# A mixer that projects 512 tokens a tile and adds its convolution taps from PSUM

**Trace summary.** How to read it: one execution, slowest core, us unless ns; L and a number is a source line. 1 busy time by engine, 2 the same in 40 slices (tenths; PEclk the granted TensorE clock), 3 DMA queues, 4 the chain that set the end, 5 groups by cost and what they waited for, 6 DMA issues and landing times. The chain is left out here.

```text
span 874.3 us, 15183 instructions; the slowest of 8 cores (861.2 to 874.3 us)
## 1 busy us (share of the span) xinstructions
PE 670.2 (77%) x5642; PEld 552.4 (63%) x5642; DVE 655.1 (75%) x1328; ACT 405.8 (46%) x793; POOL 329.0 (38%) x267
## 2 busy tenths in 40 slices
PE   3607788779879896978969862999599796658993
PEld 3506666567767775866757641788489675447883
DVE  0639797997988999899999945887589555836555
ACT  1406565565556574764746522434167440314220
POOL 0211346445554383662836752100055331602331
PEclk9999798888778798896988965999789786859998
DMA  8120000000000000000200014000144000000000
GB/s 242 52 73 14 1 11 7 1 11 12 13 9 3 13 12 12 9 5 12 84 11 10 11 43 160 0 1 1 45 131 145 27 1 2 0 5 1 1 1 25
DMA packets 33242, 26.57 MB, mean 30 GB/s; under 512 B 16280, under 2 KB 30104, under 8 KB 32724
## 3 DMA queue, kind: packets, MB, share of 16 engines
q1 hardware_dynamic: 28896, 21.33, 8.3%
q10 hardware_dynamic: 4272, 4.26, 1.7%
HBM read 24.27 MB, written 1.31 MB: 29 GB/s over the span
## 5 line engine op out<-in xcount | busy, mean ns | idle before, releaser
L681 POOL TENSOR_TENSOR mix_decay<-mix_decay,mix_cb 128x512 f32<-128x512 f32 x128 | 178.0, 1412 | 67.8 <-ACT mix_cb L609 36.6
L732 DVE SCALAR_TENSOR_TENSOR mix_xbc<-mix_raw,keep_conv_w,mix_xbc 128x256 f32<-128x256 f32 x288 | 179.3, 690 | 2.2 <-ACT mix_xbc L630 1.1
L71 PE MATMUL mix_ps_proj<-mix_x_hi,keep_w_hi 128*128 128x256 f32 x236 | 82.9, 351 | 31.5 <-POOL mix_x_lo L697 28.4
L602 ACT ACTIVATE mix_decay<-mix_ps_decay 128x1024 f32<-128x1024 f32 x64 | 65.8, 1028 | 55.5 <-PE mix_ps_decay L465 54.3
L71 PEld LDWEIGHTS mix_ps_proj<-mix_x_hi,keep_w_hi 128*128 128x128 f32 x236 | 51.4, 218 | 38.8 <-POOL mix_x_lo L697 28.8
L72 PE MATMUL mix_ps_proj<-mix_x_lo,keep_w_hi 128*128 128x256 f32 x236 | 72.8, 308 | 0.0
L73 PE MATMUL mix_ps_proj<-mix_x_hi,keep_w_lo 128*128 128x256 f32 x236 | 72.6, 308 | 0.0
L812 DVE TENSOR_TENSOR mix_state<-mix_state,mix_sums 64x256 f32<-64x256 f32 x64 | 46.1, 720 | 28.0 <-PE mix_ps_off L547 26.4
L422 PE MATMUL mix_ps_misc<-mix_decay,mix_x_blocks 128*32 128x128 f32 x1024 | 47.5, 310 | 13.2 <-ACT all_u L650 10.2
L72 PEld LDWEIGHTS mix_ps_proj<-mix_x_lo,keep_w_hi 128*128 128x128 f32 x236 | 51.9, 220 | 1.1
L73 PEld LDWEIGHTS mix_ps_proj<-mix_x_hi,keep_w_lo 128*128 128x128 f32 x236 | 51.5, 218 | 0.0
(11 more groups left out here) (401 smaller groups left out, 1936.5 us busy)
## 6 DMA issues: line engine op xcount, KB each, us to landing
sum_gu_raw<-w_gate_up SPq DMA_DIRECT2D x8, 512.0 KB, 4.0
steps_w_raw<-w_projT ACTq DMA_DIRECT2D x2, 1024.0 KB, 7.7
keep_xT<-xT SPq DMA_DIRECT2D x4, 512.0 KB, 15.8
mix_x_res<-x SPq DMA_DIRECT2D x16, 128.0 KB, 2.1
sum_d_raw<-w_down SPq DMA_DIRECT2D x8, 256.0 KB, 4.2
keep_mov<-parts_scratch SPq DMA_DIRECT2D x96, 8.0 KB
keep_mov<-mov_const SPq DMA_DIRECT2D x2, 752.0 KB
parts_scratch<-steps_parts SPq DMA_DIRECT2D x4, 192.0 KB, 8.1
```

Source lines behind the costliest of these rows:

```text
L71: nc.tensor.matmul(out, l_hi, r_hi, start=first, stop=False)
L602: nc.scalar.activation(decay[:, m % 2], ps_decay[:], ACT.Exp).then_inc(exp_done, 1)
L681: mm = nc.gpsimd.tensor_tensor(d4[:, t], d4[:, t], cb[:, sc % 2, g:g + 1, :].broadcast_to([P, 8, Q]), ALU.mult)
L732: nc.vector.scalar_tensor_tensor(to, raw[:, j, 3 - k:3 - k + GROUP], conv_w[:, j, 3 - k:4 - k], to, ALU.mult, ALU.add).then_inc(taps, 1)
```

**Timings so far.**

| | before |
|---|---|
| median of 3 runs (lowest to highest) | 876.77 us (873.73 to 910.92) |
| the profiled execution, span of its slowest core | 874.3 us |
| busy over the span: PE, DVE, ACT, POOL | 670.2, 655.1, 405.8, 329.0 us |
| from 200 to 300 us: PE, DVE, ACT, POOL busy | 87.09, 85.95, 58.06, 50.47 us |
| from 300 to 400 us: PE, DVE, ACT, POOL busy | 81.53, 94.16, 61.68, 53.61 us |
| granted TensorE clock, 200 to 300 and 300 to 400 us | 0.79 and 0.91 of full |

**Reference program.**

```python
xBCzA = jnp.einsum('bld,ed->ble', input_, in_proj_w)      # 2048 tokens x 2112 columns, 256 deep
xBC, z, A_log = xBCzA[..., :1536], xBCzA[..., 1536:2048], xBCzA[..., 2048:]
y = conv_general_dilated(xt, conv1d_weight, (1,), [(3, 0)], ...)   # 4 causal taps along the tokens, each channel by itself
xBC = silu(y + conv1d_bias)
x, Bm, Cm = xBC[..., :512], xBC[..., 512:1024], xBC[..., 1024:]
dt = softplus(A_log)
y_ssm = ssd_chunk_scan(x, -dt, Bm, Cm, 128)               # 64 heads of 8, state 64, chunks of 128 tokens
yf = y_ssm + D * x / dt
out = (yf * silu(z + z_bias)) @ out_proj_w.T
```

**Change tried.**

- A projection tile is one channel tile of 128 by 512 tokens, in one of two PSUM banks that take turns; `ps_diag` has one bank, and the transposed y goes to `ps_off`.
- `raw` and its halo are gone. ScalarE writes the last tap with the bias to `xbc`; VectorE adds the other three straight from PSUM into columns shifted by one, two and three. Three spill columns behind the 512 are added to the next group's first three.
- Projection runs 17 units ahead. The decay operands `mov` and `stat` are held in two halves of a chunk, where before two whole chunks were held.
- The first two groups of x are split in the steps phase; later ones are loaded again. The reciprocal of dt is taken chunk by chunk. The first half of a chunk's diagonal is added at the start of its third unit.

```diff
-GROUP = 256
+GROUP = 512
+SPILL = 3
+WIDTH = GROUP + 4
...
+            for g in range(2):
+                nc.scalar.activation(keep["x_hi"][:, g], xT[:, :, g * N:(g + 1) * N], ACT.Copy).then_inc(x_hi_ready, 1)
...
-        raw = b.sb("raw", [P, CONV, 3 + GROUP])
-        xbc = b.sb("xbc", [P, 2, CONV, GROUP])
+        x_in = b.sb("x_in", [P, KD, GROUP])
+        xbc = b.sb("xbc", [P, 2, CONV, WIDTH])
+        d_over_dt = b.sb("d_over_dt", [P, 2, H])
         gate = b.sb("gate", [P, 2, 4, GROUP])
...
-        ps_diag = b.ps("ps_diag", [P, 2, 512])
+        ps_diag = b.ps("ps_diag", [P, 512])
...
+        y_turn = ps_off[:].rearrange("t h p -> t (h p)")
+        LEAD = 17
...
+            for n in range(-LEAD, UNITS + 8):
+                body(n // 16, n % 16)
...
+                        for half in range(2):
+
+                            wait(sp, decay_done, 4 * (c - 1) + 2 * half + 2 if c else 0)
+                            src = scratch["parts"][c:c + 1, 32 * half:32 * half + 32]
+                            for part in range(3):
+                                rows = src[:, :, part, :]
+                                for blk in range(2):
...
+                    if tile >= 2 and (tile - 2) % 16 < CONV:
+                        pe.wait_ge(conv_read, CONV * ((tile - 2) // 16) + (tile - 2) % 16 + 1)
+                    if tile >= 2 and (tile - 2) % 16 >= CONV:
+                        pe.wait_ge(gate_read, 4 * ((tile - 2) // 16) + (tile - 2) % 16 - CONV + 1)
+                    to_proj = ps_proj[:, tile % 2]
+                    cols = slice(j * P, (j + 1) * P)
+                    for k in range(KD):
+                        mm = product3(nc, to_proj, w_hi[:, k, cols], w_lo[:, k, cols],
+                                      x_hi[:, g % 2, k, :], x_lo[:, g % 2, k, :], k == 0, k == KD - 1)
+                    mm.then_inc(proj_done, 1)
...
+                        pe.wait_ge(off_read, min(c + 1, CHUNKS))
+                        for k in range(4):
+                            mm = nc.tensor.transpose(y_turn[:, k * P:(k + 1) * P],
+                                                     y[:, (q - 1) % 2].rearrange("t h p -> t (h p)")[:, k * P:(k + 1) * P], ident[:])
...
+                    if s % 2 == 0:
+                        wait(pe, assembled, 8 * c + 2 * s)
+                    pe.wait_ge(stage_read, n + 1)
+                    for t in range(2):
+                        col = (2 * (s % 2) + t) * P
+                        mm = nc.tensor.transpose(ps_diag[:, col:col + P], turned_y[:, m % 2, t], ident[:])
+                    mm.then_inc(diag_done, 1)
...
-                            nc.scalar.activation(raw[:, 2 * p:2 * p + 2, 3:], projected, ACT.Copy)
-
-                            for t in range(2):
-                                j = 2 * p + t
-                                mm = nc.scalar.activation(xbc[:, slot, j, :], projected[:, t], ACT.Identity,
-                                                          bias=conv_b[:, j:j + 1], scale=conv_w[:, j, 3:4])
-                            mm.then_inc(raw_ready, 1)
+                        nc.scalar.activation(xbc[:, g % 2, j, 0:GROUP], projected, ACT.Identity,
+                                             bias=conv_b[:, j:j + 1], scale=conv_w[:, j, 3:4]).then_inc(begun, 1)
...
-                            for k in range(1, 4):
-                                for t in range(2):
-                                    j = 2 * p + t
-                                    to = xbc[:, slot, j, :]
-                                    if k > 1:
-                                        v.wait_ge(taps, base + 2 * (k - 2) + t + 1)
-                                    nc.vector.scalar_tensor_tensor(to, raw[:, j, 3 - k:3 - k + GROUP], conv_w[:, j, 3 - k:4 - k],
-                                                                   to, ALU.mult, ALU.add).then_inc(taps, 1)
-                            if p == 5:
-                                v.wait_ge(taps, base + 6)
-                                nc.vector.tensor_copy(raw[:, :, 0:3], raw[:, :, GROUP:]).then_inc(halo_ready, 1)
+                if 0 <= n + LEAD - 1 < UNITS and (n + LEAD - 1) % 16 < CONV:
+                    tile = n + LEAD - 1
+                    g, j = tile // 16, tile % 16
+                    conv = CONV * g + j
+                    if j == 0:
+
+                        nc.vector.memset(xbc[:, g % 2, :, GROUP:GROUP + SPILL], 0.0).then_inc(spill_clear, 1)
+                        v.wait_ge(spill_clear, g + 1)
+                    v.wait_ge(begun, conv + 1)
+                    for d in range(1, 4):
+                        to = xbc[:, g % 2, j, d:GROUP + d]
+                        if d > 1:
+                            v.wait_ge(taps, 2 * conv + d - 1)
+                        mm = nc.vector.scalar_tensor_tensor(to, ps_proj[:, tile % 2], conv_w[:, j, 3 - d:4 - d], to, ALU.mult, ALU.add)
+                        mm.then_inc(taps if d < 3 else conv_read, 1)
+                    if g:
+                        v.wait_ge(conv_read, conv + 1)
+                        first, rest = xbc[:, g % 2, j, 0:SPILL], xbc[:, 1 - g % 2, j, GROUP:GROUP + SPILL]
+                        nc.vector.tensor_tensor(first, first, rest, ALU.add).then_inc(spilt, 1)
...
-                pairs = ps_diag[:, half].rearrange("r (k a b p) -> r k a b p", k=16, a=2, b=2)
+                pairs = ps_diag[:].rearrange("r (k a b p) -> r k a b p", k=16, a=2, b=2)
```

More of the change, by code:

```diff
@@ L235, in _ @@
                 nc.gpsimd.tensor_scalar(t[:], t[:], 0.5, None, ALU.mult).then_inc(halved, 1)
+            for g in range(2):
+                pool.wait_ge(x_in[g], 16)
+                pool.wait_ge(x_hi_ready, g + 1)
+                nc.gpsimd.tensor_tensor(keep["x_lo"][:, g], xT[:, :, g * N:(g + 1) * N], keep["x_hi"][:, g].bitcast(F32), ALU.subtract).then_inc(x_lo_ready, 1)
             pool.wait_ge(hi_ready, 1)
@@ L326, in mixer_phase @@
          y_ready, yt_done, gated, yg_hi_ready, yg_lo_ready, out_done, res_done, bn_done, stat_done, stage_done, stage_read, out_read, inverse_ready, d_ready, mags_ready, mags_done, limits_ready) = (b.sem(n) for n in (
[L327 removed]
+            "init x_hi_ready x_lo_ready proj_done begun conv_read gate_read spilt taps th_ready final spill_clear "
             "decay_done exp_done g_ready diag_done assembled sums_done sums_ready xt_done blocks_ready xdec_ready "
@@ L340, in mixer_phase @@
         stage = ps_misc[:, 4 * H:8 * H]
+        y_turn = ps_off[:].rearrange("t h p -> t (h p)")
         WEIGHT = KD * FT * P
-        x_flat, raw_flat = x_raw[:].rearrange("p k t -> p (k t)"), raw[:].rearrange("p j t -> p (j t)")
-        magnitudes_of = (x_flat[:, 0:WEIGHT], x_flat[:, WEIGHT:2 * WEIGHT], raw_flat[:, 0:WEIGHT])
+        idle_slot = xbc[:, TILES % 2].rearrange("p j t -> p (j t)")
+        magnitudes_of = [idle_slot[:, k * WEIGHT:(k + 1) * WEIGHT] for k in range(3)]
         SUMMED_AT = (UNITS - 9, UNITS - 8, UNITS - 1)
+        LEAD = 17
         def load_ternary(engine, k):
@@ L349, in load_ternary, with in_group @@
                              ins[name].rearrange("(k p) c -> p k c", p=P)).then_inc(ternary_in[k], 16)
-        def proj_bank(pair):
-            return ps_diag[:, 0].rearrange("p (t c) -> p t c", t=2) if pair < 11 and pair % 2 else ps_proj[:]
         def run(engine, body):
[L357 to L367, removed]
+            for n in range(-LEAD, UNITS + 8):
+                body(n // 16, n % 16)
+        def in_group(c):
+            return (c // 4) % 2, (c % 4) * P
+        x_src = ins["xT"].rearrange("(k p) t -> p k t", p=P)
         @block.sync
@@ L372, in body @@
                 if i == SPAN - 1:
-                    sp.wait_ge(x_lo_ready, TILES)
-                    for k in range(2):
+                    sp.wait_ge(off_done, 2 * 4 * (TILES - 1))
+                    sp.wait_ge(spilt, CONV * (TILES - 1))
+                    for k in range(3):
                         load_ternary(sp, k)
-                if i == SPAN:
-                    sp.wait_ge(halo_ready, TILES + 1)
-                    load_ternary(sp, 2)
+                if 2 <= i + 2 < TILES:
+                    g = i + 2
+                    wait(sp, x_lo_ready, g - 2)
+                    sp.dma_start(x_in[:], x_src[:, :, g * GROUP:(g + 1) * GROUP]).then_inc(x_raw_in, 16)
@@ L380, in body @@
                 for q in range(4):
                     if inside(i, 4, q + 1, CHUNKS):
[L382 to L392, removed]
+                        c = 4 * i + q + 1
@@ new lines, in body @@
+                        for half in range(2):
[4 more added lines that the diff above has]
+                                for blk in range(2):
+                                    r = Q + 2 * part + blk
+                                    sp.dma_start(mov[r:r + 1, half].rearrange("o (h s) -> o h s", s=Q),
+                                                 rows[:, :, blk * Q:(blk + 1) * Q]).then_inc(parts_in[half], 16)
```

(160 more changed lines are left out.)

420 lines of the change are left out of this document (168 added, 252 removed).

**Forecast.** VectorE was taken to set the steady mixer's pace. Filling, projecting units and end units summed to 435 us before and 384 after, 51 less; with 6 taken off, the forecast was 832 us, range 810 to 858.

**After the run.** The edit saved 5.4% of the run time.

| | before | after |
|---|---|---|
| median | 876.77 us | 830.26 us (827.57 to 831.28, 4 runs) |
| the profiled execution, span of its slowest core | 874.3 us | 825.8 us |
| busy over the span: PE, DVE, ACT, POOL | 670.2, 655.1, 405.8, 329.0 us | 650.4, 601.8, 369.3, 322.4 us |

The ratio of the times is 0.9457, with a 95% interval of 0.9411 to 0.9503: 5.4% faster. Executions in which one die ran slower at a lower clock are left out of every ratio, and of the times given for the experiments.

A forecast was written before the change was run, and what follows sets the result against it.

The forecast's parts named there:

- the form of VectorE's convolution taps: In mixer units with a convolution tile, VectorE's taps fall from 2.93 to 1.69 us a unit, plus 0.15 for the carry.
- the wait between chained taps: In VectorE's taps, an estimated 60 ns for each wait, added to 692 ns for a 128x512 operation with a PSUM operand.
- TensorE's 1.2 us a unit: In the projection, six products of 412 ns replace twelve of 304, 1.2 us less, so TensorE does not become the bound.
- the length of a unit: In the steady mixer, VectorE gives back 1.1 us a unit, so a unit goes from 6.73 to about 5.6 us.
- the carry of three columns: In VectorE's work on a mixer unit, a new cost of 0.15 us a unit.
- 53 x 6.73 - 47 x 5.6: Mixer units that project: 53 at 6.73 us before, 47 at 5.6 us after.
- the price of a longer lead: Projection 17 units ahead, not 11: filling grows from 34 to 53 us, end units without projection from 11 to 17.
- 3.3 us a tile: In the filling before the first gating instruction, VectorE takes 3.3 us a tile, so sixteen tiles take 53 us.
- The units without projection at the end: At the mixer's end, about 4.0 us each: 11 x 4.0 before, 17 x 4.0 after.
- an allowance of 6: Taken off the 51 us gain for reloads of half the decay operands and pauses between engines: 6 us.
- The way to no gain that the prediction named: In the mixer, the order of waits holds units at 6.73 us; kernel about 879 us. Chance of within 2%: 0.12.

**Why the prediction was right, and which of its steps missed.**

The kernel went from 876.77 to 830.26 us; 832 was forecast, with 810 to 858.

**The main cause is the form of VectorE's convolution taps** (the multiply-adds of the shifted columns). Six operations of 128x256 from SBUF became three of 128x512 from PSUM, and VectorE's time for them fell from 3.00 to 1.74 us a unit, over the whole mixer from 179.3 to 108.0 us. With the taps alone put back into the old form (their values left out) VectorE spent 181.5 us on them, and the kernel took 889.14 us, 58.9 more than the change. That is more than the whole gain: without the new form, the rest of the change is 1.2% slower than the kernel before (ratio 1.0067 to 1.0179). The prediction had this cause, and its size: 1.69 us a unit forecast, 1.74 measured. It did not have the reason. It took the old cost from a mean of 722 ns and the new one from another operation with a PSUM operand, 692 ns, plus 60 ns for the wait between chained taps, which stood on no row. Measured, an operation takes 751 ns by itself and three in a chain 2.31 us, 0.77 each against its 0.75. That the old mean was a median of 480 ns with a tail to 1603 it did not say.

**The two halves of that cause are both real.** The width alone, taps of 256 columns still from PSUM, is worth 17.5 us (847.72 us): an operation takes 477 ns at 256 columns and 751 at 512, so half the width is well over half the time, and a tile's taps take VectorE 2.70 us for 2.31. The Trainium skill, page "VectorE: DVE Perf Modes", section "The TRN2 errata — SBUF-src ops pay a fixed extra latency per instruction", advises operations of 512 elements or more because the latency is paid once for each instruction; the taps agree in direction, with a first operand in PSUM. The source alone, taps of 512 columns with both operands in SBUF, is worth 28.5 us (858.77 us): their median stays at 753 ns, but while GpSimd works the mean is 1099 and the longest 2718 ns; ahead of GpSimd's first gating instruction (its product of decays and scores) the mean is 751. The Trainium skill, page "SBUF — State Buffer", section "Who interferes with whom", says that a VectorE instruction with two SBUF inputs contends with a GpSimd instruction that reads SBUF, and one with at most one such input does not. The trace agrees: from PSUM all 144 taps took 737 to 756 ns.

**Missed: TensorE's 1.2 us a unit, said to be saved by its wider products.** The prediction multiplied mean durations (twelve of 304 ns, six of 412). They overlap. Starts were 0.118 us apart at 256 columns and 0.235 at 512, so a tile takes 1.4 us at full clock either way. TensorE's busy time a unit went only from 5.79 to 5.55 us, and that at a granted clock of 0.85 and then 0.90. With the products cut back to 256 columns the kernel took 831.66 us, the same as the change. The prediction used the 1.2 us only to say that TensorE would not become the bound, so its sum did not hang on it. Whether TensorE shares in the pace stays open: its clock rose with the change, and no run held it fixed.

**Missed: the length of a unit, 5.6 us forecast, 6.36 measured.** Before, a unit took 7.00 us from 120 to 400 us, not 6.73: the count was taken from 100 to 450 us, which holds faster units as well. VectorE gave back 0.76 us a unit, not 1.1, since the carry of three columns costs 0.35 us a unit and not 0.15, and the reciprocals moved into the units add 0.14. VectorE's idle time grew from 0.67 to 0.79 us a unit, most of it now ahead of two operations: 10.5 of 280 us in wait for ScalarE's running sums, 8.2 in wait for TensorE's turned diagonal. The units that project gave 79.0 us, where the sum had 53 x 6.73 - 47 x 5.6 = 93.5.

**Missed: the earlier start, 11.7 us, which the prediction did not have.** The first projection came at 54.2 us, before at 65.9. The mixer starts 7.9 us earlier (54.2 for 62.1): the decay constants are half as large, and the stores of the running sums, which wait behind them in SyncE's queue, no longer end the steps phase. With the bytes put back, in twice as many transfers, the mixer started at 65.0 us and the kernel took 840.04 us, 9.8 more. The other 3.8 us is the split of x, for which the first product waited before (GpSimd's low part of x ended at 65.87 us) and which is now made in the steps phase; this is read from the rows, and no run took it back.

**Right: the price of a longer lead.** Filling, from the first projection to the first gating instruction, took 50.9 us, 33.4 before: 17.5 more, 19 forecast. Its 3.3 us a tile for VectorE stood on no row; sixteen tiles took 3.2 each, with TensorE waiting 12.7 us of it for VectorE's taps. The units without projection at the end took 62.6 us, 37.0 before: 25.6 more, 24 forecast, though both terms were too large (68 and 44). Together 43 us are given back, as forecast.

So the sum, -51 less an allowance of 6, met the measured -46.5 partly by luck, through errors of opposite sign: 14.5 us too much for the units; 11.7 missing at the start; and 6 taken off for reloads and pauses, of which no wait for the reloads shows from 120 to 400 us. The way to no gain that the prediction named, an order of waits that holds a unit at its old length, did not come about: 44 units ran where 40 had, and the one diagonal bank held TensorE up for 1.6 of 280 us.

**What to carry to other kernels.**

Where VectorE sets the pace beside a busy GpSimd, look at the minimum, median and maximum of its operations, not at the mean: a short median with a long tail was time held up here, and taking one operand straight from PSUM removed it, while wider operations did the same work in less time. Take a cost from the spacing of starts or the union of spans, not from durations times counts: both TensorE's products and VectorE's half-width taps overlap. And when a change makes a constant smaller, look at what waits behind its load in the queue.

**What was not expected of the hardware.**

- Less work for TensorE was not less time. With a third of the projection's products left out, the granted clock of the filling fell from 0.94 to 0.69 (each of the eight cores had 0.94 or more there with all products, and 0.74 or less with the third left out), and the kernel took 835.57 us, no less than the 830.26 with them. Products that were 0.235 us apart at full clock (2.4 GHz) are 0.43 apart at half clock (1.2 GHz), so the pace of all other products fell too. Two of them after the change, in a stretch at half clock:

```profile
257.45 0.63 PE L75 MATMUL mix_ps_proj<-keep_x_hi,keep_w_lo 128*128 128x512 f32 x1
257.88 0.63 PE L73 MATMUL mix_ps_proj<-keep_x_hi,keep_w_hi 128*128 128x512 f32 x1
```

The Trainium skill, page "TensorE: Matmul & The Clock Gate", section "What's actually happening", says that the throttled state is the default and activity releases it; these two runs agree in direction.
- An operation on three columns can be held for 2 us. The carry, both operands in SBUF, by its line after the change:

```profile
L741 DVE TENSOR_TENSOR mix_xbc<-mix_xbc x36: 161/163/2056, 113.6 to 381.2; 128x3 f32<-128x3 f32 x36
```

Its median is 163 ns and its mean in the units 458: it is held up like the old taps, and it cost 15.6 of 280 us.
- Held time moves between operations. With the wide taps from SBUF, the state's multiplication (64x256, both operands in SBUF) took a mean of 530 ns from 120 to 400 us, where it took 682 after the change; it was the taps that waited.
- Most of the time added to the taps showed in the kernel's time: 17.5 of 17.9 us for the cut, 28.5 of 37.0 for the source, 58.9 of 73.5 for both.
